# Attention over 16 heads: heads in pairs on the two halves of TensorE's array, values stationary, the next batch's projections at the end of the loop body

## The edit

Scores: two heads that lie in rows 0 to 63 and 64 to 127 of one q and k tile are issued one behind the other, each on 64 rows of the array, into two banks; k is no longer padded with zeros, and ScalarE alone evicts k. The scores of pair n+2 are issued ahead of the transposes of pair n. Values: v (128x64) is the stationary operand and the transposed weights (256 and 128 columns) move; the output of the two heads of a pair goes to partitions 0 to 63 and 64 to 127 and is already transposed, so the 16 transposes of the result are gone. The inverse sums are therefore needed along columns: GpSimd spreads them over 64 columns (`wide`), TensorE transposes these (`totals`), ScalarE copies them (`inverse_rows`) and VectorE multiplies (`heads`), for two pairs at a time. The first batch is projected ahead of the loop; in the loop body the projections of batch i+1 and its first two pairs of scores follow the heads of batch i, then comes the output matmul of batch i, then two of the v projections. The addition and normalization of batch i run in pass i+1. Behind the last batch a ninth set of projections and scores is made and not used.

In the diff below, cut to its core, the unchanged helper functions of the same names that only became pair-wise (`turn_x`, `project`, `projected`, `weights`, `finish`) are left out.

```diff
+        turned = [scope.psum(f"turned{n}") for n in range(2)]
+        ps_o, ps_r = scope.psum("o"), scope.psum("r")
...
+            def spread(i):
+                for g in range(4):
+                    pool.wait_ge(*rtotal_ready(i, g + 1))
+                    if g >= 2:
+                        pool.wait_ge(*rows_done(i, g - 1))
+                    nc.gpsimd.tensor_tensor(idle[:, g:g + 1], m.eps[:, 0:1], m.minus_one[:, 0:1], ALU.mult)
+                    nc.gpsimd.tensor_copy(wide[:, g % 2], rtotal[:, :, 4 * g:4 * g + 4].unsqueeze(3).to_broadcast([P, TB, 4, DH]))\
+                      .then_inc(wide_ready.sem, 1)
             with pool.Fori(0, NB) as i:
-                fin.normalize(pool, i, m)
+                fin.normalize(pool, i, m, m.XN_behind)
+                spread(i)
+            fin.normalize(pool, NB, m, m.XN_behind)
...
+            def scores(i, n):
+                rows = [slice(h * DH, (h + 1) * DH) for h in range(2)]
+                to = [banks[2 * n % 4 + h] for h in range(2)]
+                for h in range(2):
+                    nc.tensor.matmul(to[h][:, 0:P], qT[rows[h], n, 0:P], kT[rows[h], n, 0:P], start=True, stop=True)
+                for h in range(2):
+                    last = nc.tensor.matmul(to[h][:, P:3 * P], qT[rows[h], n, P:S], kT[rows[h], n, :], start=True, stop=True)
+                last.then_inc(scores_done.sem, 1)
+            def turn(i, n):
+                pe.wait_ge(*wts_ready(i, n + 1))
+                pe.wait_ge(*(wtsT_ready(i, n) if n else v_ready(i, UNITS)))
+                for h in range(2):
                     for b in range(3):
-                        last = nc.tensor.transpose(tring.bank(T0 + h)[:, b * P:(b + 1) * P],
-                                                   wts[:, h % 4, b * P:(b + 1) * P], m.ident)
-                    last.then_inc(wtsT_done.sem, 1)
-
-                def values(h):
-                    if h == 0:
-                        pe.wait_ge(*o_free.before(i, 4))
-                    pe.wait_ge(*turn_free(i, UNITS + h + 1))
-                    w, c = wtsT[:, h % 4, :], slice(h * DH, (h + 1) * DH)
-                    to = [ps_o[:, t, h // NP, h % NP * DH:(h % NP + 1) * DH] for t in range(TB)]
-                    nc.tensor.matmul(to[0], w[:, 0:P], v[:, 0, c], start=True, stop=True)
-                    nc.tensor.matmul(to[1], w[:, P:2 * P], v[:, 0, c], start=True, stop=False)
-                    return nc.tensor.matmul(to[1], w[:, 2 * P:3 * P], v[:, 1, c], start=False, stop=True)
-
-                for n in range(H + AHEAD + 1):
-                    if n < H:
-                        scores(n)
-                    if 0 <= n - AHEAD < H:
-                        turn(n - AHEAD)
-                    if n > AHEAD:
-                        last = values(n - AHEAD - 1)
-                last.then_inc(pv_done.sem, 1)
-                for n in range(4):
-                    t, c = divmod(n, 2)
-                    pe.wait_ge(*o_free(i, n + 1))
-                    pe.wait_ge(*tring.empty(i, O0 + n))
-                    for j in range(4):
-                        p = 4 * c + j
-                        last = nc.tensor.transpose(tring.bank(O0 + n)[:, j * P:(j + 1) * P], o[:, t, p * P:(p + 1) * P],
-                                                   m.ident)
-                    last.then_inc(oT_done.sem, 1)
-                pe.wait_ge(*tring.empty(i, Y0))
+                        last = nc.tensor.transpose(turned[h][:, b * P:(b + 1) * P],
+                                                   wts[:, 2 * n % 4 + h, b * P:(b + 1) * P], m.ident)
+                last.then_inc(wtsT_done.sem, 1)
+            def values(i, n):
+                if n == 0:
+                    pe.wait_ge(*y_taken(i))
+                elif n % 2 == 0:
+                    pe.wait_ge(*oT_ready(i, n // 2))
+                pe.wait_ge(*wtsT_ready(i, n + 1))
+                at = n % 2 * S
+                for t, (src, to) in enumerate(((slice(0, S), slice(at, at + S)), (slice(S, S + P), slice(at + P, at + S)))):
+                    for h in range(2):
+                        c = (2 * n + h) * DH
+                        nc.tensor.matmul(ps_o[h * DH:(h + 1) * DH, to], v[:, t, c:c + DH], wtsT[:, 2 * n % 4 + h, src],
+                                         start=t == 0, stop=t == 1)
+            def totals(i, g):
+                pe.wait_ge(*wide_ready(i, g + 1))
+                if g:
+                    pe.wait_ge(*(xT_ready(i + 1) if g == 2 else rows_ready(i, g)))
+                for j in range(2):
+                    for t in range(TB):
+                        at = j * S + t * P
+                        last = nc.tensor.transpose(ps_r[:, at:at + P],
+                                                   wide[:, g % 2, t, 2 * j:2 * j + 2, :].rearrange("p h d -> p (h d)"), m.ident)
+                last.then_inc(rows_done.sem, 1)
+            def output(f):
+                pe.wait_ge(*oT_ready.before(f, 4))
...
+            turn_x(0)
+            pe.wait_ge(*xT_ready(0))
+            for n in range(2 * UNITS):
+                if n >= 4:
+                    pe.wait_ge(*kq_free(0, n - 3))
+                project(0, n)
+            for n in range(UNITS):
+                project_v(0, n)
+            pe.wait_ge(*kq_free(0, 2 * UNITS))
+            scores(0, 0)
+            scores(0, 1)
+            pe.wait_ge(*cleared(0))
+            output(0)
+            with pe.Fori(0, NB) as i:
+                for n in range(NP):
+                    if n + 2 < NP:
+                        pe.wait_ge(*scores_free(i, n + 1))
+                        scores(i, n + 2)
+                    else:
+                        if n + 2 == NP:
+                            pe.wait_ge(*xT_ready(i + 1))
+                        pe.wait_ge(*scores_free(i, n + 1))
+                        project(i + 1, 2 * (n + 2 - NP))
+                        project(i + 1, 2 * (n + 2 - NP) + 1)
+                    turn(i, n)
+                    if n == 5:
+                        pe.wait_ge(*rows_ready(i, 2))
+                        turn_x(i + 1)
+                    if n:
+                        values(i, n - 1)
+                    if n and n % 2 == 0:
+                        totals(i, n // 2 - 1)
+                values(i, NP - 1)
+                totals(i, 3)
+                for n in range(4, 8):
+                    pe.wait_ge(*kq_free(i + 1, n - 3))
+                    project(i + 1, n)
+                project_v(i + 1, 0)
+                project_v(i + 1, 1)
+                pe.wait_ge(*kq_free(i + 1, 2 * UNITS))
+                scores(i + 1, 0)
+                scores(i + 1, 1)
+                output(i + 1)
+                project_v(i + 1, 2)
+                project_v(i + 1, 3)
...
+            def size(i, n):
+                act.wait_ge(*scores_done(i, n + 1))
+                if n >= 2:
+                    act.wait_ge(*max_ready(i, n - 1))
+                for h in range(2):
+                    last = nc.scalar.activation(sizes[:, 2 * n % 4 + h, :], banks[2 * n % 4 + h][:, 0:3 * P], ACT.Abs)
+                last.then_inc(scores_free.sem, 1)
+            def weights(i, n):
+                act.wait_ge(*max_ready(i, n + 1))
+                if n >= 2:
+                    act.wait_ge(*wtsT_done(i, n - 1))
+                for h in range(2):
+                    for t, part in enumerate((slice(0, P), slice(P, 3 * P))):
+                        last = nc.scalar.activation(wts[:, 2 * n % 4 + h, part], masked[:, 2 * n % 4 + h, part], ACT.Exp,
+                                                    bias=nmax[:, t, 2 * n + h:2 * n + h + 1], scale=-1.0,
+                                                    accum_out=total[:, t, 2 * n + h:2 * n + h + 1])
+                last.then_inc(wts_ready.sem, 1)
+            def inverse_rows(i, g):
+                act.wait_ge(*rows_done(i, g + 1))
+                if g >= 2:
+                    act.wait_ge(*oT_ready(i, g - 1))
+                nc.scalar.copy(inverse[:, g % 2, :], ps_r[:]).then_inc(rows_ready.sem, 1)
+            prime(act, oT_ready)
+            turn_x(0)
+            for n in range(2 * UNITS):
+                projected(0, n)
+                for n in range(NP):
+                    size(i, n)
+                    if n >= 1:
+                        weights(i, n - 1)
+                    if n % 2 == 1 and n >= 3:
+                        inverse_rows(i, (n - 3) // 2)
+                    if n == 6:
+                        turn_x(i + 1)
+                projected(i + 1, 0)
+                projected(i + 1, 1)
+                weights(i, NP - 1)
+                for n in range(2, 2 * UNITS):
+                    projected(i + 1, n)
+                    if n == 3:
+                        inverse_rows(i, 3)
...
+            def projected_v(f, n):
+                t, c = divmod(n, 2)
+                cols = slice(c * 512, (c + 1) * 512)
+                dve.wait_ge(*v_done(f, n + 1))
```

(141 more changed lines are left out.)

60 lines of the change are left out of this document (4 added, 56 removed).

## The computation

```python
q = (x @ Wq + bq).reshape(b, s, H, DK).transpose(0, 2, 1, 3)
k = (x @ Wk + bk).reshape(b, s, H, DK).transpose(0, 2, 1, 3)
v = (x @ Wv + bv).reshape(b, s, H, DV).transpose(0, 2, 1, 3)
scores = jnp.einsum('bhqd,bhkd->bhqk', q, k) / np.sqrt(DK).astype(np.float32)
reweighted = jnp.abs(scores)
causal = jnp.tril(jnp.ones((s, s), dtype=bool))
logits = jnp.where(causal, reweighted, -jnp.inf)
w = jax.nn.softmax(logits, axis=-1)
o = jnp.einsum('bhqk,bhkd->bhqd', w, v)
o = o.transpose(0, 2, 1, 3).reshape(b, s, H * DV)
return o @ Wo + bo
```

## Where the time went without the edit

| what | value |
|---|---|
| time, median of 3 runs | 2124.55 us (2123.55 to 2127.97) |
| profiled execution | 2126.44 us, span 2124.6 us |
| first transpose of x in the stage | 641.5 us |
| last work of the stage (GpSimd, tokens) | 1050.84 + 0.61 us |
| mean granted clock of TensorE, whole span | 0.836 |

### Its profile

One profiled execution on the slowest core, in us unless ns is written; L12 is line 12 of the kernel. 1 busy time (PEld: TensorE's weight loads), 2 busy tenths in 40 slices (PEclk: granted clock), 3 DMA queues, 4 the chain that ended last, 5 costly groups with the idle time before them and its releaser, 6 DMA issues. The chain is left out here.

```text
span 2124.6 us, 34128 instructions
## 1 busy us (share of the span) xinstructions
PE 1489.5 (70%) x10582; PEld 985.6 (46%) x10582; DVE 1197.5 (56%) x3668; ACT 781.5 (37%) x1950; POOL 457.5 (22%) x678
## 2 busy tenths in 40 slices
PE   4998699975738999999789996772444538543483
PEld 3666344453416777777644444441332335322352
DVE  3665588875235555555578887323555552367523
ACT  2544243341325666666433443332122212311232
POOL 1111211114740000000111111672101115401253
PEclk9999698886978999999878897896667659866597
DMA  5000300001123000000000000111000001100011
GB/s 173 15 10 13 107 5 5 5 11 35 50 61 101 3 2 5 2 2 2 5 6 5 5 2 20 45 49 54 5 0 5 5 21 36 42 20 5 27 37 54
DMA packets 55759, 56.19 MB, mean 26 GB/s; under 512 B 7944, under 2 KB 45968, under 8 KB 55568
## 3 DMA queue, kind: packets, MB, share of 16 engines
q1 hardware_dynamic: 47760, 39.16, 5.9%
q0 software_dynamic: 7936, 16.27, 2.6%
HBM read 30.96 MB, written 15.93 MB: 22 GB/s over the span
## 5 line engine op out<-in xcount | busy, mean ns | idle before, releaser
L454 POOL DMA_INDIRECT rows_y<-e_yb,e_p_index x124 | 122.5, 988 | 123.3 <-ACT e_yb L2094 79.8
L448 POOL DMA_INDIRECT e_xg<-rows_x,e_p_index x124 | 121.9, 983 | 116.1 <-DVE e_p_index L414 79.5
L1128 DVE RECIPROCAL lt_rden<-lt_psum_pv 128x256 f32<-128x256 f32 x64 | 112.5, 1758 | 29.5 <-PE lt_psum_pv L955 27.6
L1261 PE MATMUL e_psum_bank<-e_W,e_tT 128*128 x156 | 91.7, 671 | 44.0 <-ACT e_tT L1313 42.5
L2138 DVE TENSOR_SCALAR e_hT<-e_psum_bank,e_b 128x128 f32<-128x128 f32 x184 | 51.9, 344 | 120.0 <-PE e_psum_bank L2029 119.9
L1363 DVE TENSOR_TENSOR e_hid<-e_silu,e_psum_bank 128x256 f32<-128x256 f32 x78 | 32.9, 421 | 149.0 <-ACT e_silu L1323 149.0
L1548 ACT ACTIVATE at_wts<-at_masked,at_nmax 128x128 f32<-128x128 f32 (+1 forms) x256 | 113.0, 445 | 4.1 <-DVE at_nmax L1597 3.2
L1592 DVE COPY at_wtsT<-at_psum_bank 128x384 f32<-128x384 f32 x128 | 71.4, 558 | 73.7 <-ACT at_sizes L1540 55.1
L1038 ACT ACTIVATE lt_wts<-lt_psum_unit 128x768 f32<-128x768 f32 x128 | 97.2, 809 | 26.5 <-PE lt_psum_unit L931 26.1
L923 PE MATMUL lt_psum_unit<-mask_q,ident_bf 128*128 128x384 bf16 x256 | 79.4, 400 | 30.1 <-DVE lt_mx L1112 22.9
L1112 DVE TENSOR_REDUCE lt_mx<-lt_psum_unit 128x2 f32<-128x512 f32 x128 | 87.0, 680 | 0.0
(11 more groups left out here) (419 smaller groups left out, 4000.2 us busy)
## 6 DMA issues: line engine op xcount, KB each, us to landing
e_y<-rows_y SPq DMA_DIRECT2D x24, 256.0 KB, 4.2
rows_x<-tokens SPq DMA_DIRECT2D x1, 2496.0 KB, 14.4
lt_xin<-tokens SPq DMA_DIRECT2D x18, 128.0 KB, 2.0
e_W<-in_L_ffn_w SPq DMA_DIRECT2D x2, 1024.0 KB, 7.2
rows_x<-e_tn SPq DMA_DIRECT2D x8, 256.0 KB, 2.3
e_W<-in_L_ffn_W SPq DMA_DIRECT2D x1, 2048.0 KB
rows_x<-e_xn SPq DMA_DIRECT2D x8, 256.0 KB, 2.3
e_xg<-rows_x,e_p_index POOLq DMA_INDIRECT x124, 2.5
```

Source lines behind the costliest of these rows:

```text
L448: self.nc.gpsimd.indirect_dma_start(self.xg[b % SLOTS][:], None, self.m.rows_x, at)\
L454: self.nc.gpsimd.indirect_dma_start(self.m.rows_y[0:self.places.K * ROWS_X, :], at, self.yb[b % STORES][:], None)\
L1128: done = steps.done(nc.vector.reciprocal(rden[:, g % 2, :], pv[g % 2][:, 1, :]))
L1261: nc.tensor.matmul(ps_h[b % 2][:], tT[b % 2][:], w13[:, bass.ds(expert[b] * 2, 2 * F0)], start=True, stop=True)\
```

## On the chip

Slower: a run takes 0.98% more time than it did.

The changed kernel takes 2149.88 us (median of 4 runs, 2148.70 to 2151.02) against 2126.26 us for the kernel before on the same chip: ratio 1.0098, 95% interval 1.0077 to 1.0118. The change is slower, by 23.6 us. The profiled execution has a span of 2146.6 us, 22.0 more than before.

What follows compares the result with a forecast made beforehand. TensorE bounds the kernel before; afterwards ScalarE's work and waits set the heads (31.6 us), TensorE's queue mainly the rest (17.1): 48.7 us a batch instead of 50.6. Fifteen us gained less some 13 at the ends gave 2123 us, between 2096 and 2150.

Steps and rivals of the forecast that it cites:

- The clock: TensorE's clock, 1.00 before, might fall with its gaps: 2 to 3 us more a batch, 2145 us; slower overall 0.39.
- The sum of 48.7 us a batch: Whole batch in the loop: heads and the stretch to the next batch take 48.7 us instead of 50.6.
- What bounded the kernel: TensorE bounds the kernel before; its load falls from 46 to about 33 us a batch, scores and values 0.7 each.
- The order of ScalarE's queue: In the heads, copies of inverse sums wait on TensorE's queue: ScalarE stands still about 2.0 us three times, 1.1 for x.
- The new pass at full clock: Heads take 31.6 us, with 7.1 of ScalarE standing still; last weights to next batch's first take 17.1.
- The pass that it was compared with: A batch in the kernel before takes 50.6 us, TensorE busy for 46.4 of them.
- What stands against the gain: At the loop's ends, projections ahead of it and the unused ninth set cost some 13 us.
- Direction: Whole kernel: 15 us less in eight batches, net about 2 us less; faster by over 0.2% with chance 0.41.

## Looking back

### Why the prediction was wrong

**The clock: this is the step that failed, and the main cause of the measured outcome.** The sum of 48.7 us a batch was worked out at a clock of 1.00, which the kernel before had in most of its passes (0.99 on the mean). Once TensorE was relieved it waited for ScalarE, 3.07 us ahead of the first transposes of a batch and 2.2 to 2.3 us at three more places, and its granted clock was 0.90 over the passes. In a steady pass it read 0.50 for 10.2 of 51.3 us. Six transposes took 1.50 us in such a stretch and 0.87 outside. Filling those gaps with transposes that nobody uses brought the clock to 1.00 and made the kernel 18.9 us faster (2149.9 to 2131.0 us; 16 us by the ratios to the kernel before, 1.0098 and 1.0021). Seven passes became 19.6 us shorter (365.9 to 346.3), with the order of the work as it was. That is 16 to 19 of the 23.6 us that the change lost. The page "TensorE: Matmul & The Clock Gate" of the Trainium skill says in the section "What's actually happening" that "the default state is throttled, and activity releases the throttle". The runs agree: more activity and otherwise the same program gave 1.00 instead of 0.90. The forecast did name a fall of the clock, as the strongest way to be slower, and its price of 2 to 3 us a batch was right: the mean over seven passes was 2.8. It left the fall out of the sum.

**What bounded the kernel: right in kind, the load mis-sized.** TensorE was busy for over nine tenths of a pass, and the change relieved it: a pair's scores, transposes and values went from 3.3 us to 2.5. But its load was to fall from 46 to about 33 us a batch and fell to 36.5 at full clock. Scores of a pair took 0.90 and values 0.80 us, not 0.7 each. The 33 doesn't come out of the forecast's own terms either: scores and values take 9.6 us off, which leaves 36.8, and the sixteen transposes of the result that go are nearly made up for by the sixteen new ones of the sums.

**The order of ScalarE's queue: right in kind and nearly in size.** The forecast was that ScalarE would stand still three times about 2.0 us and once 1.1 us a pass, since each copy of the inverse sums waits for TensorE work queued behind the transposes of the weights just ahead of it. At full clock the waits measured 2.41, 2.41, 2.49 and 1.18 us, 8.5 instead of 7.1. Moving the copies behind the next pair's work, with TensorE's clock held at 1.00 in both kernels, took the pass from 49.02 to 45.69 us: this order costs 3.3 us a pass. That is less than the waits, because most of them stayed: ScalarE waited 10.7 us a pass for the transposed sums and x with the copies in their old place, the wait between two batches included, and still 6.6 us in the new one.

**The new pass at full clock: right, in part by luck.** The forecast was 31.6 us for the heads and 17.1 between the batches, 48.7 in all. With the gaps of TensorE filled and nothing else changed the parts took 31.4 and 17.6 us, 49.0 in all. Within the heads two errors cancelled: ScalarE stood still 1.4 us longer than forecast, and its own work there was 22.3 us and not 23.8.

**The pass that it was compared with: misread.** The forecast took 50.6 us for a batch before, from a window that was 0.8 us longer than a pass (307 matmul instructions in it, 299 in a pass). At a clock of 1.00 a pass took 49.8 us, and the mean of the seven was 50.04. So the gain at full clock was 0.8 us in a steady pass and not 1.9.

**What stands against the gain: right in sum, wrong in place.** The forecast had 13 us for projecting the first batch ahead of the loop and for the unused ninth set. The start cost nothing: the first exponentials came at 659.0 us instead of 660.9. The end cost 14.0 us, 7.3 in the heads of the last batch, which are longer but have no next batch to gain from, and 6.7 behind them. Start and end together cost 12.1. Leaving the unused set out took 11.0 us from the stage and 8.0 from the median of the kernel.

**Direction.** The forecast of 2 us less was the small difference of 15 us gained in the passes and 13 us lost at the ends. At full clock the passes gained only 4.0 of the 15: the pass before was shorter than read, seven passes take the gain and not eight, and the first pass of the new kernel took 52.2 us even then. The end still cost 11.8 us, so the stage would have been longer without any loss of clock, and the kernel with its gaps filled was indeed 0.21% slower than the kernel before (0.06 to 0.35%). The sign was therefore missed by the sum itself, by some 6 us. The clock made a loss of about 4 us one of 23.6.

### What to carry to other kernels

When a change relieves TensorE until another engine sets the pass, count its new idle gaps and look for work to fill them: here the time saved on the array came back as a lower clock, 2.2 us in a pass of 51, and unused transposes recovered it. Look at what a copy waits for in the other engine's queue, and let at least one unit of the copying engine's own work stand between the producer and the copy: that was worth 3.3 us a pass. Check that the window a pass is read from holds the instructions of one pass and no more; 0.8 us too much here was 6 us of forecast gain over eight batches. Software pipelining across passes has a price at the end of the loop (14 us here, 11 of them for work that is not used) that must be set against a gain per pass. Seven passes at 0.8 us each did not pay for it. With the copies moved and the gaps filled a pass took 45.7 us instead of 49.8, and the kernel was 1.0% faster than the kernel before.

### What the runs showed of the hardware that was not expected

- A TensorE that is busy 41 of 51 us in every steady pass did not keep its clock, and the low stretches came at the same places in each of these passes. Gaps of nearly one length behaved differently: behind the one of 2.32 us that ended at 833.1 us the clock stayed at 1.00; it fell at 842.4, 1.4 us behind the end of one of 2.33, and at 852.7, 0.2 us behind the end of one of 2.22. Which gap brings a fall is not settled by these runs.
- Moving copies on ScalarE, and VectorE's multiplications with them, took a third of the low time out of a pass (6.8 us at 0.50 instead of 10.2) without any filler. So an edit on other engines changes TensorE's clock, and its worth can't be read from one run; it took the pair of runs with gaps filled to part 3.3 us of order from 2.2 of clock.
- The clock in the kernel before was not 1.00 throughout either: two of the seven passes had a low stretch and took 50.7 us instead of 49.8.
- Matmuls on alternating halves gave a factor of 1.6 at full clock, not 2: 0.80 us for values of 2 x 384 columns in float32, where the full array needs 0.43 us for 256 columns, so 1.29 for the same columns one after the other. For scores it was 0.90 us, a factor of 1.4. The page "TensorEngine Tiling (Array Packing)" of the Trainium skill, section "Key Properties", says that tiles operate independently; the trace agrees that they overlap, though 0.80 us is longer than the 0.65 of a perfect overlap.
- The stages that follow, with no line of them changed, took 1067 to 1074 us from one kernel to another; a difference of a few microseconds in the whole program is better read from the stage.
